# Adding x to the last group's projected heads on TensorE, with ScalarE copying the sum out of the bank

### Which function is being tuned?

```python
x = layernorm(x + attention(x) @ Wproj)      # 16 heads one after another; each adds a bias from the head before
logits = x @ gate_w.T
sel, rw = argmax(logits), sigmoid(max(logits))
out = sum over experts e of, for the rows with sel == e:
      (xs @ w_up[e].T * silu(xs @ w_gate[e].T)) @ w_down[e].T,  xs = x * rw
x = layernorm(x + out)
```

### Which lines change?

In the last group, each tile's bank gets one more float32 matmul behind the two of the projection: the identity matrix times the tile of x. It waits for x to have landed. ScalarE then copies the bank over x in the buffer, where VectorE had added the bank to x. In the other three groups nothing is changed. The timetable is told that `f_add` of the last group belongs to ScalarE with 0.55 us; its entries for `f_pa` and `f_pb` stay at 0.96 us.

```diff
             for two in range(2):
-                job += [Stage("f_pa", (n, two), hold=2.6, after=(("f_load", n),)), Stage("f_pb", (n, two)),
+                job += [Stage("f_pa", (n, two), hold=2.6, after=(("f_load", n),) + ((("f_early" if ahead else "f_x", n),) if last else ())), Stage("f_pb", (n, two)),
                         Stage("f_add", (n, two), frees=True, after=(("f_early" if ahead else "f_x", n),)), Stage("f_stat", (n, two))]
...
-    ON_SCALAR = dict(f_norm=0.5, t_scale=0.4, t_turned=0.27, t_norm=0.5)
+    ON_SCALAR = dict(f_add=0.55, f_norm=0.5, t_scale=0.4, t_turned=0.27, t_norm=0.5)
...
-    ON_BOTH = ("t_scale", "t_turned", "t_norm", "f_norm")
+    ON_BOTH = ("t_scale", "t_turned", "t_norm", "f_norm", "f_add")
...
+                        last, tile = q // QUADS == GROUPS - 1, 2 * two + j
                         for k in range(KT):
-                            tile = 2 * two + j
                             made = engine.matmul(room[:, j * C:(j + 1) * C], f.ho[:, k, tile * P:(tile + 1) * P],
-                                                 w_proj[:, k, :], start=(k == 0), stop=(k == KT - 1))
+                                                 w_proj[:, k, :], start=(k == 0), stop=(k == KT - 1 and not last))
+                        if last:
+                            pe.wait_ge(f.x_sig, 16 * FIN_OF[q][1])
+                            made = engine.matmul(room[:, j * C:(j + 1) * C], ident[:, :], f.x2[:, tile, 0:C], start=False, stop=True)
                         if j == 1:
                             made.then_inc(s["f_pb"], 1)
...
+                    elif kind == "f_add":
+                        q, two = n
+                        f = finishers[FIN_OF[q][0]]
+                        act.wait_ge(s["f_add"], early["f_add"])
+                        act.wait_ge(s["f_pb"], nth["f_pb", n])
+                        engine.copy(f.x2[:, 2 * two:2 * two + 2, 0:C], room.rearrange("p (n c) -> p n c", n=2)).then_inc(s["f_add"], 1)
```

### What did one profiled run look like?

How to read it: one execution, slowest core, us unless ns; L and a number is a source line. 1 busy time by engine, 2 the same in 40 slices (tenths; PEclk the granted TensorE clock), 3 DMA queues, 4 the chain that set the end, 5 groups by cost and what they waited for, 6 DMA issues and landing times. The chain is left out here.

```text
span 3346.2 us, 95190 instructions
## 1 busy us (share of the span) xinstructions
PE 2956.3 (88%) x29668; PEld 1653.2 (49%) x29668; DVE 2740.9 (82%) x9904; ACT 3046.9 (91%) x8909; POOL 2145.2 (64%) x6194
## 2 busy tenths in 40 slices
PE   7899988998999889999999988999999988889765
PEld 3444444444555445555555544555555544555554
DVE  8777787877888888889899887888988988888844
ACT  4899999999999999999999998999999999999434
POOL 6677776776565577677567667667746754665256
PEclk8999999999999999999999999999999999999877
DMA  5333333332434434444364433344444332445554
GB/s 173 120 87 121 96 109 109 91 115 84 132 107 115 115 103 116 129 123 124 106 176 130 113 89 118 105 136 135 127 136 129 111 95 61 124 127 146 157 155 142
DMA packets 278427, 400.49 MB, mean 120 GB/s; under 512 B 62117, under 2 KB 177837, under 8 KB 277920
## 3 DMA queue, kind: packets, MB, share of 16 engines
q1 hardware_dynamic: 262672, 356.01, 36.3%
q0 software_dynamic: 14976, 37.34, 3.9%
q10 hardware_dynamic: 272, 1.05, 0.1%
HBM read 289.38 MB, written 104.40 MB: 118 GB/s over the span
## 5 line engine op out<-in xcount | busy, mean ns | idle before, releaser
L1445 ACT ACTIVATE att_a<-att_a,neg_max 128x128 f32<-128x128 f32 (+7 forms) x2048 | 1663.3, 812 | 32.2 <-DVE neg_max L1576 30.3
L1455 ACT ACTIVATE att_t<-scores 128x1024 f32<-128x1024 f32 (+7 forms) x2048 | 1397.7, 683 | 61.0 <-PE scores L1265 51.0
L1263 PE MATMUL scores<-q_stack,k_stack 104*128 104x512 bf16 (+3 forms) x3072 | 842.0, 332 | 128.6 <-ACT att_t L1455 104.4
L1281 PE MATMUL pv<-att_t,v_sb 128*32 128x256 f32 (+7 forms) x16384 | 723.8, 294 | 14.5 <-DVE o_sb L1607 9.2
L1576 DVE CUSTOM_DVE_ANT_0 att_a<-scores,window 128x512 f32<-128x512 f32 (+3 forms) x1020 | 592.6, 591 | 151.0 <-ACT att_a L1445 64.9
L1576 DVE CUSTOM_DVE_ANT_0 att_a<-side,window 128x512 f32<-128x512 f32 (+3 forms) x1028 | 586.5, 580 | 145.8 <-ACT att_a L1445 73.1
L1281 PEld LDWEIGHTS pv<-att_t,v_sb 128*32 128x32 f32 x16384 | 429.7, 110 | 356.0 <-issue 191.4
L1263 PEld LDWEIGHTS scores<-q_stack,k_stack 104*128 104x128 bf16 x3072 | 264.0, 98 | 507.5 <-ACT att_t L1455 301.5
L1250 PE MATMUL scores<-k_stack,q_stack 99*128 99x512 bf16 (+3 forms) x1531 | 480.7, 336 | 34.4 <-DVE neg_max L1576 20.2
L1250 PE MATMUL side<-k_stack,q_stack 99*128 99x512 bf16 (+3 forms) x1541 | 477.1, 332 | 37.1 <-DVE neg_max L1576 16.8
L1455 ACT ACTIVATION_READ_ACCUMULATOR att_t<-scores 128x1 f32 x2048 | 494.9, 242 | 0.0
(11 more groups left out here) (346 smaller groups left out, 5110.3 us busy)
## 6 DMA issues: line engine op xcount, KB each, us to landing
runner_r<-in_experts SPq DMA_DIRECT2D x137, 384.0 KB
of_proj<-in_xt SPq DMA_DIRECT2D x49, 1024.0 KB
qk_parts<-of_proj SPq DMA_DIRECT2D x128, 384.0 KB
q_stack<-qk_parts SPq DMA_DIRECT2D x256, 96.0 KB
k_stack<-qk_parts SPq DMA_DIRECT2D x256, 96.0 KB
q_stack<-qk_parts SPq DMA_DIRECT2D x256, 64.0 KB
k_stack<-qk_parts SPq DMA_DIRECT2D x256, 64.0 KB
head_out<-o_sb SPq DMA_DIRECT2D x252, 64.0 KB
```

The source lines that it names most:

```text
L1263: engine.matmul(scores[:, c0:c1], ks[0:ROWS_B, j * P:(j + 1) * P], qs[0:ROWS_B, j * P + c0 - base:j * P + c1 - base], start=True, stop=True)
L1281: made = engine.matmul(pv[32 * c:32 * c + 32, 0:2 * P].rearrange("p (n r) -> p n r", r=STRIP)[:, j:TB, :], lhsT, w[:, 0:TB - j, c * STRIP: ...
L1445: engine.activation(taken, taken, EXP, scale=-1.0, bias=neg_max[:, n, i:i + 1], accum_out=row_sum[:, n, i:i + 1]).then_inc(s_exp_a, 1)
L1455: engine.activation(att_t[:, ring:ring + end - base], scores[:, base:end], EXP, accum_out=col_sum[:, n, j:j + 1]).then_inc(s_exp_b, 1)
```

### How long did it take before?

| what | value |
|---|---|
| time, median of 3 runs | 3352.82 us (3350.83 to 3356.37) |
| the profiled execution's own time | 3348.0 us |
| its span | 3346.2 us |
| TensorE matmuls busy | 2956.3 us (88%) |
| VectorE busy | 2740.9 us (82%) |
| ScalarE busy | 3046.9 us (91%) |
| GpSimd busy | 2145.2 us (64%) |
| mean granted TensorE clock | 0.971 |

### What was expected?

It expected the VectorE bound at the last group's finishing to become a TensorE bound of nearly the same length, the last one-hot 2 us later: 3352.8 + 2 = 3354.8 us, less about 1 us for the clock, so 3354 us, range 3344 to 3364.

### Faster or slower?

Run time stayed within half a per cent, up by 0.38%.

The kernel got slower: 3360.79 us median (3352.26 to 3371.74, 24 runs) against 3347.99 us (3340.88 to 3357.07, 24 runs) for the kernel before. The ratio is 1.0038, 95% interval 1.0029 to 1.0048, which is 10 to 16 us. The two profiled executions differ by 9.4 us (spans of 3355.6 and 3346.2 us); that of the changed kernel took 3357.66 us, 3.1 us less than its median.

What follows compares the result with a forecast made beforehand.

Steps and rivals of the forecast that it cites:

- The cost of a product: Last group's projections on TensorE: each float32 identity product is two instructions, 0.44 us, so 32 cost 14 us.
- The last bank: End of the last projection on TensorE: near 3154 us in place of 3145 us, 14 us added less about 5 us.
- the chain behind the last bank: Last quad's copy, statistics, root, gate and one-hot: about 8 us where it took 12 us from the last addition.
- the 11 us of additions: Sixteen additions of 0.69 us taken off VectorE, nearly all in the stretch where it was said to set the pace.
- ScalarE carried its part: ScalarE in the last group: room for sixteen copies of 512 columns, 0.65 us each, 10 us in all.
- The other side of the forecast: TensorE takes the products mostly in bank waits, VectorE's full 11 us come off the chain: 3343 us; faster had chance 0.22.
- a shorter drop of the clock: Clock drop behind the last group's finishing: shorter after the change, about 1 us off the total.
- Its reading of half the clock: Profile of the kernel before: clock at half in 3155 to 3160 us, expected to move along with the work behind.
- a chance of 0.28: Whole kernel: the chance given to slower by over 0.2%, beside 0.5 for within 0.2% and 0.22 for faster.

### Why the time went up

The main cause of the measured outcome is the 32 identity products on TensorE. They stand in a stretch where TensorE was already full, and nearly their whole length came on top. With the products left out, and ScalarE's copies and the changed order kept, the kernel took 3341.4 us against 3342.3 us for the kernel before, ratio 0.9997 (0.9987 to 1.0007); with the products alone, VectorE copying and the old order kept, it took 3357.2 us, ratio 1.0047 (1.0030 to 1.0063); with the whole change the ratio is 1.0038 (1.0029 to 1.0048).

- **The cost of a product was sized right.** The forecast took 0.44 us for each and 14 us for all. In the trace after, the two instructions of a product take 0.43 us on the chain of waits, 13.8 us for 32, and kernels with and without them differ by 13 us from the first projection to the last bank, in either order of the queues. The Trainium skill gives four passes through the array for true float32 in "FP8 and Floating Point Precision", section "TensorE Precision Notes". The trace agrees: as an estimate from that figure, 4 x 256 columns at the 2.4 GHz that the granted clock of 1.00 stands for are 0.427 us, and 0.43 us was measured.
- **The last bank came when it was forecast.** The forecast let it slip by 9 us, 14 us less 5 us of other tiles' work that could go behind. It slipped from 48.4 to 57.4 us after the first projection, 9.0 us. Of the other tiles' matmuls, 4.4 us lay between the projections before, and none after. They moved behind the last projection, and as much moved on behind the last one-hot: between the last bank and the last one-hot TensorE is busy for 6.1 us before and for 6.0 us after.
- **The step that failed is the chain behind the last bank.** The forecast had it "freed of the queue on DVE" and 8 us long. It took 14.3 us, and 14.4 us without the products; before it was 15.3 us. VectorE is busy for 12.76 of those 14.30 us. Only two of the sixteen additions had stood behind the last bank, 1.4 us, and the chain got 1.0 us shorter; the many small instructions of the last quads and of the tiles of the group before stayed. The last quad's sum was copied out at 3156.6 us and its statistics started at 3162.65 us, because other work stood ahead of them in VectorE's queue, some of it waiting for TensorE's matmuls of those tiles, which ended at 3160.9 us. So that term was 6 us too small: with 14.3 us for 8, the forecast's own sum for the last one-hot is 8 us later in place of 2 us, and the trace has 8.0 us.
- **Which engine set the pace was read off busy time.** The forecast took nearly all of the 11 us of additions to lie where VectorE sets the pace, and called VectorE nearly full from 3105 us. From 3105 to 3110 us it was busy for 2.26 of 5 us. By the chain of waits of the kernel before it sets the pace only from 3138.9 us on, and 3 of the 16 additions, 2.1 us, lie behind that point. Up to the last bank TensorE was busy for 47.37 of 48.38 us and VectorE for 36.71 us. With the copies on ScalarE and the new order, but without the products, the last one-hot came 4.9 us sooner after the first projection, 3.4 us of it because matmuls of other tiles had been put off, and the time was the same. The 11 us were nowhere to be had.
- **ScalarE carried its part.** The copy took 0.59 us where 0.65 us was estimated. With its copies kept and the products left out the time is that of the kernel before, so no cost of them shows.
- **The other side of the forecast**, a time of 3343 us if the products fell into bank waits, didn't come: there were about 1 us of such gaps on TensorE in the 48 us (47.37 of 48.38 us busy).
- **The clock behind the stretch.** The forecast took off 1 us for a shorter drop of the clock. The mean granted clock behind the last one-hot was 0.76 before and 0.74 after, so nothing of that shows. Its reading of half the clock from 3155 to 3160 us was low as well: the profile has 0.62 there in the mean, and 0.50 from 3160 us on.
- The order of the queues had been laid down with 0.96 us for a projection stage that now takes 1.29 us. With the right figure the ratio was 1.0024 (1.0012 to 1.0037). It may have cost some microseconds of the 13; the intervals overlap, so that is not shown.
- **The size.** The forecast was 1 us over the 3352.8 us that three runs had given for the kernel before; 24 runs of it give 3348.0 us, so the change measured is 12.8 us, and the outcome, slower by 0.38%, had been given a chance of 0.28. That 3360.8 us still lies within 3344 to 3364 us is in part luck: the three runs were 4.8 us high, and 12.8 us on top of them would have been 3365.6 us. The trace accounts for 8.0 us of the loss, up to the last one-hot, and 9.4 us over the span. The profiled execution of the changed kernel was 3.1 us faster than its median, which makes up nearly all of the step from 9.4 to 12.8 us, but where the slower executions lose it was not traced. The work put off behind the last one-hot, two tiles' expert matmuls, may be part of it; that is not shown, and with the products alone, where nothing is put off, the time also lost more (15 us) than the stretch (10.4 us).

### What carries over to other kernels?

An addition moved into TensorE as an identity product isn't free: a 128x256 tile in float32 costs 0.43 us of TensorE, and 32 of them cost 13 us here, where TensorE had 1 us of gaps in 48. Before taking work off an engine that looks full, ask what gaps the other engines have in the same stretch, and at what point of the chain of waits that engine takes over (here for the last 21 of 64 us): what was taken off it in front of that point wasn't worth its length here. Work that is taken off a queue shortens the last chain only if it stood in that chain, so look at what the queue still has to do behind the last input, and not at its total. And a stretch that got shorter may only have put work off: count what stands behind it as well.

### What did the runs show of the hardware?

A copy of 512 float32 columns from a bank took VectorE 0.69 us, the same as an addition with a second operand; on ScalarE it took 0.59 us. The granted clock was 1.00 from the first projection to the last bank in all five kernels, and in the kernel before still 1.00 from 3150 to 3155 us, where TensorE was busy for 2.42 of 5 us. It fell once TensorE had run out of work. After the change that was behind the last gate matmul, which started at 3160.83 us; TensorE's next one started at 3169.80 us, and the mean was 0.64 from 3165 to 3170 us, where it had been 0.62 from 3155 to 3160 us before. In the five microseconds after that, 3170 to 3175 us, it was at 0.50, which is the lower level of 1.2 GHz. So a fuller TensorE only moved the drop: behind the last one-hot the mean was 0.76 before and 0.74 after.
